# Latent attention: the inverse of the denominators on GpSimd as a power of minus one

### What is the reference?

```python
def _L0_attn_ref(x, Wq, Wkv_down, Wk_up, Wv_up, Wo):
    q = (x @ Wq.T).reshape(b, t, N_HEADS, HEAD_DIM)
    kv_latent = x @ Wkv_down.T
    k = (kv_latent @ Wk_up.T).reshape(b, t, N_HEADS, HEAD_DIM)
    v = (kv_latent @ Wv_up.T).reshape(b, t, N_HEADS, HEAD_DIM)
    scores = jnp.einsum('bqhd,bkhd->bhqk', q, k) * scale
    attn = jax.nn.softmax(scores, axis=-1)
    out = jnp.einsum('bhqk,bkhd->bqhd', attn, v)
    return out.reshape(b, t, N_HEADS * HEAD_DIM) @ Wo.T
```

### Which lines change?

The reciprocal leaves VectorE's program. GpSimd gets, ahead of its multiply of each pair, a `tensor_tensor` with the operation `pow` over the same 128x512 denominators, the exponent being a column of -1.0 read again for every element. The column is set once at the start of the kernel. The semaphore `b_inv` is now raised by GpSimd; ScalarE still waits on it before it writes into a denominator buffer again.

```diff
+        minus = sb(st, "minus_one", [P, 1])
...
                 dve.wait_ge(pv_pair, PASSES + 2 * h + 2)
                 nc.vector.tensor_copy(OU[rows_of(h), h // 2, :], OB2[0:DH, h % 2, :]).then_inc(b_o, 1)
-                if h % 2:
-                    dve.wait_ge(b_den, h + 1)
-                    if h >= 5:
-                        dve.wait_ge(b_out, h // 2 - 1)
-                    nc.vector.reciprocal(DA[:, h // 2 % 2, 0, :], DP[:, h // 2 % 2, :]).then_inc(b_inv, 1)
...
+            nc.gpsimd.memset(minus[:], -1.0)
...
             for p in range(PAIRS):
+                pool.wait_ge(b_den, 2 * p + 2)
+                gt(DA[:, p % 2, 0, :], DP[:, p % 2, :], minus[:].to_broadcast([P, N]), ALU.pow).then_inc(b_inv, 1)
                 pool.wait_ge(b_inv, p + 1)
                 pool.wait_ge(b_o, 2 * p + 2)
                 gt(OU[:, p, :], OU[:, p, :], DA[:, p % 2, 0, :], ALU.mult).then_inc(b_out, 1)
```

### What did one profiled run look like?

The page is one execution under the profiler, slowest core; times in us unless marked ns, Lnnn a source line. Parts: engine busy times, 40 slices in busy tenths (PEclk is TensorE's granted clock), DMA queues, the critical chain, the costliest instruction groups (busy, mean ns, idle before and its releaser), DMA issues.

```text
span 1870.6 us, 25222 instructions
## 1 busy us (share of the span) xinstructions
PE 1743.7 (93%) x7078; PEld 1203.6 (64%) x7078; DVE 1309.9 (70%) x1562; ACT 938.5 (50%) x1262; POOL 651.3 (35%) x546
## 2 busy tenths in 40 slices
PE   6999999999999799999999999988979899978998
PEld 3666666666646577777767775654557487467586
DVE  4687787878778799999999996376476311666212
ACT  4222222222218699999999995363355233345232
POOL 3111111111104466666666664000225133426042
PEclk8999999999998899999999999999979899969899
DMA  5576766767564745544555551001110221110021
GB/s 179 150 176 176 178 175 173 179 174 178 142 171 130 253 150 156 164 156 155 158 164 154 157 159 57 3 1 57 74 46 1 85 78 41 55 44 1 17 90 51
DMA packets 160376, 220.26 MB, mean 118 GB/s; under 512 B 14192, under 2 KB 84208, under 8 KB 159152
## 3 DMA queue, kind: packets, MB, share of 16 engines
q1 hardware_dynamic: 160304, 219.38, 40.3%
HBM read 144.74 MB, written 72.35 MB: 116 GB/s over the span
## 4 chain that ended last, share of the span: by engine, by line
PE 69%; issue 15%; DVE 9%; ACT 3%; POOL 3%; DMA 2%; DVEq 0%; SPq 0%; POOLq 0%; ACTq 0%
PE out L557 20%; PE out L625 7%; PE scores L613 6%; PE out L626 6%; PE scores L614 6%; PE scores L578 5%; PE scores L700 2%; PE out L940 2%; PE scores L924 1%; PE scores L940 1%; ACT q_hi_twice L961 1%; DVE p_lo_ring L1353 1%; DVE cross_max L1329 1%; POOL c_v_hi_lo L1776 1%; DMA k_one_ring<-k_kept 1%
## 5 line engine op out<-in xcount | busy, mean ns | idle before, releaser
L1329 DVE TENSOR_REDUCE cross_max<-scores 128x1024 f32 (+1 forms) x272 | 318.8, 1219 | 101.0 <-PE scores L578 101.0
L1353 DVE TENSOR_TENSOR p_lo_ring<-scores,p_hi_ring 128x1024 fp32r<-128x1024 f32 x272 | 330.8, 1216 | 18.6 <-ACT scores L1047 18.0
L1046 ACT ACTIVATE p_hi_ring<-scores 128x1024 fp32r<-128x1024 f32 x272 | 279.3, 1027 | 55.0 <-PE scores L614 50.9
L1047 ACT ACTIVATE scores<-scores 128x1024 f32<-128x1024 f32 x272 | 277.6, 1021 | 0.0
L613 PE MATMUL scores<-q_hi_twice,k_ring 128*128 128x512 f32 x544 | 229.0, 421 | 13.5 <-DMA k_one_ring<-k_kept 11.9
L625 PE MATMUL out<-p_hi_ring,v_ring 128*128 128x512 f32 x544 | 230.7, 424 | 6.4 <-DVE p_lo_ring L1353 6.4
L1672 POOL TENSOR_TENSOR den_last<-den_last,p_lo_ring 128x512 f32<-128x512 f32 x128 | 166.2, 1299 | 154.3 <-DVE p_lo_ring L1353 153.8
L614 PE MATMUL scores<-q_lo_shift,k_one_ring 65*128 65x512 f32 x544 | 217.6, 400 | 0.0
L1644 POOL TENSOR_TENSOR ctx_lo<-probs,ctx_hi 128x512 fp32r<-128x512 f32 x64 | 83.6, 1308 | 379.1 <-ACT ctx_hi L961 379.1
L626 PE MATMUL out<-p_lo_ring,v_ring 128*128 128x512 f32 x544 | 215.5, 396 | 0.0
L1669 POOL TENSOR_TENSOR den_last<-den_last,p_hi_ring 128x512 f32<-128x512 f32 x128 | 165.6, 1294 | 23.2 <-ACT p_hi_ring L1046 7.0
(11 more groups left out here) (282 smaller groups left out, 3088.4 us busy)
## 6 DMA issues: line engine op xcount, KB each, us to landing
v_kept<-out_acc SPq DMA_DIRECT2D x68, 512.0 KB, 3.4
k_ring<-k_kept SPq DMA_DIRECT2D x136, 256.0 KB, 3.0
v_ring<-v_kept SPq DMA_DIRECT2D x136, 256.0 KB, 2.7
k_kept<-probs_hi SPq DMA_DIRECT2D x136, 128.0 KB, 2.3
k_kept<-probs_lo SPq DMA_DIRECT2D x136, 128.0 KB, 2.2
k_one_ring<-k_kept SPq DMA_DIRECT2D x136, 128.0 KB, 3.2
ffn_ring<-wffn SPq DMA_DIRECT2D x22, 768.0 KB, 4.4
probs<-ctx_t SPq DMA_DIRECT2D x64, 256.0 KB, 4.2
```

Source lines behind the costliest of these rows:

```text
L1046: nc.scalar.activation(PHR[:, k, :, :], SP[k][:], ACT.Exp, scale=SCALE_A).then_inc(e_hi, 1)
L1047: nc.scalar.activation(SP[k][:], SP[k][:], ACT.Exp, scale=SCALE_A).then_inc(e_done, 1)
L1329: nc.vector.tensor_reduce(CMX[:, 2 * p:2 * p + 2, qt, at].rearrange("p h c -> p (h c)"), SP[j % 3][:], AX_X, ALU.max).then_inc(ap_used, 1)
L1353: tt(PLR[:, k, :, :], SP[k][:], PHR[:, k, :, :], ALU.subtract).then_inc(pl_done, 1)
```

### What were the times without the change?

| | |
|---|---|
| median of 3 runs | 1869.65 us (1869.15 to 1876.88) |
| profiled execution: its own time | 1872.42 us |
| profiled execution: span | 1870.6 us |
| TensorE busy | 1743.7 us (93%) |
| VectorE busy | 1309.9 us (70%) |
| ScalarE busy | 938.5 us (50%) |
| GpSimd busy | 651.3 us (35%) |
| latent loop and its output product | about 1234 to 1302 us of the span |

### What was expected?

GpSimd's queue of four powers and multiplies was taken to bind from the first full denominator: with a power of about 11 us, 4 x 11 - 32.7 = +11.3 us, giving 1881 us, range 1863 to 1920 us.

### Did it help?

Run time went up by 15.8%.

| | before | after |
|---|---|---|
| median | 1870.64 us (1869.15 to 1876.88, 4 runs) | 2166.53 us (2163.33 to 2170.58, 4 runs) |
| span of the profiled execution | 1870.6 us | 2163.1 us |
| GpSimd busy | 651.3 us (35%) | 976.8 us (45%) |
| VectorE busy | 1309.9 us (70%) | 1296.1 us (60%) |

The ratio is 1.158 (95% interval 1.154 to 1.161): the kernel became 295.9 us slower.

What follows compares the result with a forecast made beforehand.

Steps and rivals of the forecast that it cites:

- the price of a power on GpSimd: Length D of each pair's power on GpSimd, estimated at eight to nine passes of the 1.27 us kind, about 11 us.
- two regimes: End of the latent loop: GpSimd keeps up and the end moves by D - 8.75, or its queue binds; meeting near 8 us.
- 4D - 32.7 us: Shift of the end if four powers and multiplies queue on GpSimd from the first full denominator; forecast +11.3 us.
- 8.75 us come free: Taking four reciprocals off VectorE ends the loop about 5.4 us earlier and shortens the tail by 3.35 us.
- TensorE's waits in the loop: TensorE waits three times for VectorE's split of scores, delayed by reciprocals; 5.4 us in all, expected to go.
- the lower bound: GpSimd's 1.27 us multiply, taken as the least length D a power there could have.
- The strongest way to a faster kernel: Power costs no more than VectorE's 3.35 us reciprocal, ending at about 1864 us; faster by over 0.5% given chance 0.04.

### Why was the prediction wrong?

**The side was right, the size wrong by a factor of 26, and one term did it.** The change was forecast to cost 11.3 us, at 1881 us and within 1863 to 1920 us; it cost 295.9 us. The step that failed is the price of a power on GpSimd. It was put at about 11 us for 128x512 elements, as eight to nine passes of a 1.27 us multiply, on the ground that a power is a logarithm, a product and an exponential. It takes 81.92 us, some 65 such multiplies; what GpSimd does in this time no run shows. No row of the trace of before had a power, and counting steps of the formula didn't stand in for a measurement. The range rested on the same guess: its upper end allowed for a power of about 20 us, a quarter of the true length. That the side came out right is in part luck: with this sum a power has to take more than 8.2 us for the kernel to become slower, the guess lay only 3 us above that, and no row of the trace put it there.

**The structure of the sum was right.** The prediction had two regimes: GpSimd keeps up with the loop, and one power is exposed; or it doesn't, and four powers with four multiplies follow each other from the first full denominators on. For the second it gave an end that moves by 4D - 32.7 us with D the length of the power. With the measured D of 81.92 us this is 295.0 us; the stretch from the first full denominators to the last part of the output product grew from 38.12 to 333.00 us, by 294.9 us. The main cause of the slowdown is thus the length of the power, four times in a row on GpSimd, which was busy for 332.61 us of those 333.00 us.

**Runs that bear this out.** A multiply by the same broadcast column, in the place of the power and with the same waits, brought the kernel to 1860.37 us, beside 1868.55 us of the kernel before on the same chip, so neither the place, nor the broadcast column of a multiply, nor the new chain between the engines costs time. With the power over half the columns it took 41.12 us, and the kernel 2006.58 us: between these two lengths the price goes by columns, 159 ns each, and is no fixed cost of an instruction. With three pairs back on VectorE and only the last on GpSimd the stretch grew by 78.5 us, which is one power less one reciprocal (81.94 - 3.35 us). An exponent of -0.75 in place of -1.0 left the length at 81.92 us. How the length depends on the size of the denominators, on the number of partitions, or on an exponent that stands in full beside every element wasn't tried.

**The gain was real but small.** The prediction saw 8.75 us come free less the price of what replaces the reciprocal: 5.4 us of TensorE's waits in the loop and the 3.35 us at its end. With the multiply of 1.04 us in place of the power (less than the 1.27 us that the prediction took as the lower bound) that makes 7.7 us. Measured were 9.2 us in the stretch from the first full denominators to the last part of the output product, and 8.2 us in the medians (ratio 0.9963, interval 0.9945 to 0.998). TensorE's waits were on the path, as forecast: those in the loop fell from 5.4 to 0.4 us, and the one ahead of the last part of the output product from 2.9 to 0.6 us, 7.3 us in all. The other 1.9 us of the stretch are matmuls: TensorE was busy for 27.87 us where it had been for 29.80 us, at a granted clock of 1.00 where it had been 0.96. In this one profiled execution with the multiply the last part of the output product was also 1.7 us shorter and all behind it 4.8 us shorter; the prediction had neither, and whether they come from the edit isn't shown.

**The other side.** The strongest way to a faster kernel was a power of no more than the reciprocal's 3.35 us. It is 24 times as long. The Trainium skill, in "GPSIMD Engine Reference", section 4.1 (Engine selection), sends elementwise add, multiply and maximum to VectorE, with GpSimd at about half the speed. The trace of the kernel after agrees for additions of 128x512 elements: 1.29 us on GpSimd and 0.68 us on VectorE, which takes one operand from PSUM, a factor of 1.9 (length in ns as least, median and most, then first and last start):

```profile
L1365 DVE TENSOR_TENSOR den_pairs<-den_pairs,scores x136: 662/676/680, 571.0 to 1143.2; 128x512 f32<-128x512 f32 x136
...
L1680 POOL TENSOR_TENSOR den_sum<-den_pairs x8: 1268/1288/1310, 653.9 to 1144.7; 128x512 f32<-128x512 f32 x8
```

For the inverse, a power on GpSimd and a reciprocal on VectorE, the two engines stand at 81.92 and 3.35 us, so the factor for additions doesn't carry over to it.

### What carries over to other kernels?

Before work is moved to an idle engine, the operation itself has to be measured there: an engine that is at half speed in additions was 24 times slower here in an inverse that it had to form as a power. Where the price of a new operation is unknown, write the sum as a function of it, with the threshold at which the change stops paying (8.2 us here, where 4D - 32.7 is nothing), and let the range be as wide as that ignorance. A slow operation in a queue counts as often as it stands there, once the engine no longer keeps up with its producers, and the waits of the other engines behind it are not to be added to it.

### What did the runs show of the hardware?

- A float32 power on GpSimd, over 128 partitions and with the exponent a broadcast column, took 159 ns for each column and 0.3 us besides: 81.92 us for 512 columns and 41.12 us for 256, the same within 0.02 us from one to the next, and with exponents of -1.0 and, for 512 columns, -0.75.
- A multiply on GpSimd whose second operand is a broadcast column took 1.04 us for 128x512, where one with two full operands took 1.26 to 1.29 us.
